# Graph layer on one core: Q made from y behind P, P scaled by two engines, and the last pair's work reordered

**Profile.** One profiled execution on the slowest core, in us unless ns is written; L12 is line 12 of the kernel. 1 busy time (PEld: TensorE's weight loads), 2 busy tenths in 40 slices (PEclk: granted clock), 3 DMA queues, 4 the chain that ended last, 5 costly groups with the idle time before them and its releaser, 6 DMA issues.

```text
span 1086.4 us, 21392 instructions
## 1 busy us (share of the span) xinstructions
PE 874.7 (81%) x5667; PEld 803.1 (74%) x5667; DVE 893.9 (82%) x3356; ACT 648.9 (60%) x2564; POOL 790.6 (73%) x845
## 2 busy tenths in 40 slices
PE   5995587988888888878888888888888788877764
PEld 3785577887878778777877778878788678767663
DVE  7876578788987998898898899799889789868874
ACT  3883555665765676667576566666666646454441
POOL 7774777777777777777777777777777777777760
PEclk9997667668796886798688688678878866766665
DMA  9984223233332333233333333323333333333320
GB/s 237 287 240 126 71 71 84 83 80 89 81 95 77 95 84 91 76 98 87 86 83 88 82 93 88 83 77 98 87 85 90 84 84 89 89 83 82 83 73 21
DMA packets 85545, 105.36 MB, mean 97 GB/s; under 512 B 27044, under 2 KB 67640, under 8 KB 85416
## 3 DMA queue, kind: packets, MB, share of 16 engines
q0 software_dynamic: 27616, 58.71, 20.5%
q1 hardware_dynamic: 56696, 45.01, 14.5%
q10 hardware_dynamic: 1104, 0.18, 0.1%
HBM read 90.95 MB, written 12.88 MB: 96 GB/s over the span
## 4 chain that ended last, share of the span: by engine, by line
POOL 54%; issue 20%; DVE 13%; PE 8%; DMA 3%; DVEq 1%; ACT 1%; SPq 0%; POOLq 0%; ACTq 0%
POOL gath L474 54%; DVE z L609 4%; PE agg_ps L1202 2%; DMA gath<-p_table,src_all 2%; DVE z L595 2%; PE pre_ps L1229 2%; PE agg_ps L912 1%; PE oht_ps L1214 1%; PE agg_ps L1235 1%; DVE nt L566 1%; DVE nt L564 1%; DVE onehot L491 1%; DVE z L544 1%; DVE nt L562 1%; DVEq L498 1%
## 5 line engine op out<-in xcount | busy, mean ns | idle before, releaser
L474 POOL DMA_INDIRECT gath<-p_table,src_all x767 | 725.6, 946 | 244.0 <-issue 230.6
L912 PE MATMUL agg_ps<-onehot,gel 128*128 128x80 f32 x1664 | 256.2, 311 | 89.8 <-ACT gel L780 85.1
L912 PEld LDWEIGHTS agg_ps<-onehot,gel 128*128 128x128 f32 x1664 | 237.0, 222 | 115.9 <-issue 70.2
L762 ACT ACTIVATE gel<-z 128x128 f32<-128x128 f32 x832 | 244.9, 299 | 81.1 <-DVE z L544 64.6
L780 ACT ACTIVATE gel<-z 128x512 f32<-128x512 f32 x208 | 129.1, 628 | 240.8 <-DVE z L595 240.2
L905 PE MATMUL pre_ps<-win_q,edge_t 128*128 128x128 f32 x1664 | 256.9, 323 | 13.2 <-ACT edge_t L747 7.9
L905 PEld LDWEIGHTS pre_ps<-win_q,edge_t 128*128 128x128 f32 x1664 | 249.4, 238 | 16.2 <-ACT edge_t L747 11.9
L609 DVE SCALAR_TENSOR_TENSOR z<-z,nt,agg_ps 128x128 f32<-128x128 f32 x832 | 254.9, 340 | 1.9
L544 DVE TENSOR_TENSOR z<-pre_ps,gath 128x512 f32<-128x512 f32 x192 | 125.5, 682 | 115.5 <-DMA gath<-p_table,src_all 112.6
L762 ACT ACTIVATION_READ_ACCUMULATOR gel<-z 128x1 f32 x832 | 158.4, 190 | 0.0
L893 PE MATMUL oht_ps<-ident_bf,onehot 128*80 128x128 bf16 x832 | 99.5, 291 | 68.1 <-DVE onehot L491 67.9
(11 more groups left out here) (122 smaller groups left out, 944.1 us busy)
## 6 DMA issues: line engine op xcount, KB each, us to landing
edge_t<-in_rbf_t SPq DMA_DIRECT2D x104, 128.0 KB
gath<-p_table,src_all POOLq DMA_INDIRECT x767
x_u<-in_x SPq DMA_DIRECT2D x51, 121.0 KB
out<-out_u SPq DMA_DIRECT2D x51, 121.0 KB
x_s<-in_x SPq DMA_DIRECT2D x12, 512.0 KB, 5.9
win_q<-q_table SPq DMA_DIRECT2D x104, 40.0 KB
p_table<-gel SPq DMA_DIRECT2D x12, 256.0 KB, 4.5
q_table<-gel SPq DMA_DIRECT2D x12, 256.0 KB, 5.5
```

The costliest lines, as they stand in the source:

```text
L474: pool.indirect_dma_start(out=gath[:, par, h, t, :], out_offset=None, in_=p_table, in_offset=bass.IndirectOffsetOnAxis(ap=(src_all[:, g * ...
L762: ins = nc.scalar.activation(gel[:, h, t, :], z[:, par, h, t, :], ACT.Square, accum_out=ssum[:, par, 2 * h * GT + t:2 * h * GT + t + 1])
L912: return nc.tensor.matmul(win_ps[:, h, 0:WIN], gel[:, h, t, :], onehot[:, slot, t, :], start=start, stop=(t == GT - 1), skip_group_check=True)
```

**Timings so far.**

- time, median of 3 (lowest to highest): 1086.01 us (1085.74 to 1086.38)
- the profiled execution: its own time; its span: 1088.28 us; 1086.4 us
- TensorE busy; weight loads: 874.7 us (81%); 803.1 us (74%)
- VectorE busy: 893.9 us (82%)
- ScalarE busy: 648.9 us (60%)
- GpSimd busy: 790.6 us (73%)
- first P gather starts; last starts: 95.5 us; 1053.7 us
- chain of work that ended last: GpSimd 54%, issue 20%, VectorE 13%, TensorE 8%

**Computes.**

```
h    = relu(layernorm(x))
xf   = layernorm(h @ ntm_w.T + ntm_b) * norm_g + norm_b            # 6250 x 128
ea   = edge_attr @ rtm_w.T + rtm_b                                 # 106250 x 128
pre  = concat(xf[src], xf[dst], ea) @ l1_w.T + l1_b                # 106250 x 128
m    = gelu(layernorm(pre) * ln_g + ln_b) @ l2_w.T + l2_b
agg  = segment_sum(m, dst, 6250)
out  = x + agg @ mtn_w.T
```

**Modification.** In the node stage's steps only P is made. Its four tiles of a chunk are scaled by two engines, two by ScalarE and two by VectorE. y is kept for all nodes, in the space of `acc`, the edge stage's accumulator. Behind the steps TensorE makes the late weights and then Q from the kept y; ScalarE scales nine of the 13 chunks of Q and VectorE four, and the stores of Q and the clearing of `acc` follow there. GpSimd's wait ahead of its gathers is for the stores of P, as before. The bias of Q goes through 16 rows of `win_q` that meet rows of ones in `edge_t`. VectorE makes the early weights after the first steps on the first chunk. In the edge stage the last pair but one is handled like the others. In the last pair the reciprocal root of the second group stands between the scalings of the first, and both groups' sums, copies and messages stand together at the end. The last result is stored through ScalarE's queue. The diff, cut to its core:

```diff
+
+Q_ON_DVE = (5, 7, 9, 11)
+Q_SLOTS = 2 * X_RING
...
         gel = sb("gel", [P, 2, GT, FEAT])
-        acc_u = sb("acc_u", [P, 2, UNIT])
+        acc_u = x_v[:, 0, 0:2 * UNIT].rearrange("p (s n) -> p s n", s=2)
...
-        pq_s = gel[:, :, :, :].rearrange("p s t f -> p s (t f)").rearrange("p s (c f) -> p s c f", c=CT)
+        p_s = gel[:, :, 0:CT, :]
+        q_s = x_s[:, :, :].rearrange("p t h -> p (t h)").rearrange("p (s t f) -> p s t f", s=Q_SLOTS, t=CT)
...
-            def late_pair(p, par):
-
+            def last_pair():
+
+                p, par = PAIRS - 1, 1
                 add_gathered(p, par, 0, True)
-                for h in range(2):
-                    one_hot(2 * p + 2 + h, (2 * par + h + 2) % 4, True)
                 for n in range(NT_STEPS):
                     rstd_step(p, par, 0, n)
-                normalise(p, par, 0, False)
                 for h in range(2):
                     add_sums(2 * p - 2 + h, h)
                 for h in range(2):
                     count_diagonal(2 * p + h, h, 2 * par + h)
+                if results:
+                    add_x_unit(dve, UNITS - 4, own_slot(UNITS - 4), 0)
                 add_gathered(p, par, 1, True)
-                for n in range(NT_STEPS):
-                    rstd_step(p, par, 1, n)
+                normalise(p, par, 0, True)
+                if results:
+                    add_x_unit(dve, UNITS - 3, own_slot(UNITS - 3), 0)
                 normalise(p, par, 1, False)
-                if results:
-                    add_x_unit(dve, p - UNIT_LAG, 1 - par, 0)
-
-            def last_pair():
-
-                p, par = PAIRS - 1, 1
-                for h in range(2):
-                    add_gathered(p, par, h, True)
-                    if h == 1:
-                        if results:
-                            add_x_unit(dve, UNITS - 3, own_slot(UNITS - 3), 0)
-                        add_last_messages(2 * p, 0)
-                    for n in range(NT_STEPS):
-                        rstd_step(p, par, h, n)
-                    normalise(p, par, h, False)
-                    if h == 0:
-                        for before in range(2):
-                            add_sums(2 * p - 2 + before, before)
-                        for now in range(2):
-                            count_diagonal(2 * p + now, now, 2 * par + now)
-                        if results:
-                            add_x_unit(dve, UNITS - 4, own_slot(UNITS - 4), 0)
+                add_last_messages(2 * p, 0)
                 add_last_messages(2 * p + 1, 1)
                 if results:
                     for u in range(UNITS - 2, UNITS):
...
             def pair(p, par, first, warm):
-                if isinstance(p, int) and p == PAIRS - 2:
-                    late_pair(p, par)
-                    return
...
             def last_pair():
 
@@ -868,11 +837,13 @@
                 squares(p, par, 0, False)
                 for h in range(2):
                     copy_sums(2 * p - 2 + h, h, True)
+                squares(p, par, 1, False)
                 gelu(p, par, 0)
-                squares(p, par, 1, False)
-                last_sums(2 * p, 0)
                 gelu(p, par, 1)
-                last_sums(2 * p + 1, 1)
+                for h in range(2):
+                    last_sums(2 * p + h, h)
+                if results:
+                    store_unit(act, UNITS - 1, own_slot(UNITS - 1), 0)
...
@@ -1004,18 +975,18 @@
                     messages(2 * p - 2 + h, h)
                 if results:
                     result_unit(pe, UNITS - 4, own_slot(UNITS - 4), 0)
+                    result_unit(pe, UNITS - 3, own_slot(UNITS - 3), 0)
                 for h in range(2):
-                    pe.wait_ge(agg_added, 2 * p + h)
+                    pe.wait_ge(agg_added, 2 * p)
                     for t in range(GT):
                         if t % HALF == 0:
                             pe.wait_ge(gelu_ready, 4 * p + 2 * h + 1 + t // HALF)
-                        ins = sum_tile(h, 2 * par + h, t, t == 0)
+                        ins = sum_tile(h, 2 * par + h, t, t == 0 and h == 0)
                     ins.then_inc(agg_ready, 1)
-                    if results and h == 0:
-                        result_unit(pe, UNITS - 3, own_slot(UNITS - 3), 0)
-                    pe.wait_ge(sums_copied, 2 * p + h + 1)
+                for h in range(2):
+                    pe.wait_ge(sums_copied, 2 * p + 2)
                     pe.wait_ge(diag_ready, 2 * p + 2)
-                    message(h, True)
+                    message(h, h == 0)
                 if results:
                     for u in range(UNITS - 2, UNITS):
                         result_unit(pe, u, own_slot(u), 0)
...
+        def wait_q_scaled(eng, c):
+
+            if c in Q_ON_DVE:
+                eng.wait_ge(q_by_dve, Q_ON_DVE.index(c) + 1)
+            else:
+                eng.wait_ge(q_by_act, sum(n not in Q_ON_DVE for n in range(c + 1)))
...
+        def yc_of(c, t, rows):
+            return acc[:, c * CHUNK + t * P:c * CHUNK + t * P + rows]
...
-                if is_step(k, LAG_PQ):
-
-                    pe.wait_ge(w_done, N_WEIGHTS)
...
                     pe.wait_ge(p_scaled, c + 1)
-                    pe.wait_ge(q_scaled, c + 1)
+                    pe.wait_ge(p_high_scaled, c + 1)
                     for t in range(tiles):
-                        for part in range(2):
-                            nc.tensor.matmul(pq_ps[0:rows, slot, part, t, :], yc_s[:, slot, t * P:t * P + rows],
-                                             ab_t[:, part * FEAT:(part + 1) * FEAT], start=True, stop=True)
+                        nc.tensor.matmul(pq_ps[0:rows, slot, t // 2, t, :], yc_of(c, t, rows), ab_t[:, 0:FEAT],
+                                         start=True, stop=True)
...
             over_steps(pe, step)
+            late_weights()
+            pe.wait_ge(p_high_scaled, FULL_CHUNKS + 2)
+            for c in range(CHUNKS):
+                tiles, rows = chunk_size(c)
+                if c >= 2:
+                    wait_q_scaled(pe, c - 2)
+                for t in range(tiles):
+                    ins = nc.tensor.matmul(pq_ps[0:rows, c % 2, 1, t, :], yc_of(c, t, rows), ab_t[:, FEAT:2 * FEAT],
+                                           start=True, stop=True)
+                ins.then_inc(q_ready, 1)
...
-                    for t in range(tiles):
-                        ins = nc.scalar.activation(pq_s[0:rows, 1 - slot, t, 0:FEAT],
-                                                   pq_ps[0:rows, 1 - slot, 0, t, :], ACT.Copy,
-                                                   scale=rs[0:rows, 1 - slot, 4, CT + t:CT + t + 1])
+                    for t in range(min(tiles, CT // 2)):
+                        ins = nc.scalar.activation(p_s[0:rows, 1 - slot, t, :], pq_ps[0:rows, 1 - slot, 0, t, :],
+                                                   ACT.Copy, scale=r_all[0:rows, c + LAG_PQ, CT + t:CT + t + 1])
                     ins.then_inc(p_scaled, 1)
...
-                    nc.scalar.activation(yc_s[:, 1 - slot, 0:n], y_ps[:, 0:n], ACT.Identity,
+                    nc.scalar.activation(acc[:, c * CHUNK:c * CHUNK + n], y_ps[:, 0:n], ACT.Identity,
...
             over_steps(act, step)
+            for c in range(CHUNKS):
+                if c in Q_ON_DVE:
+                    continue
+                tiles, rows = chunk_size(c)
+                act.wait_ge(q_ready, c + 1)
+
+                if c >= Q_SLOTS:
+                    act.wait_ge(q_out[c % Q_SLOTS], 16)
+                for t in range(tiles):
+                    ins = nc.scalar.activation(q_s[0:rows, c % Q_SLOTS, t, :], pq_ps[0:rows, c % 2, 1, t, :], ACT.Copy,
+                                               scale=r_all[0:rows, c + LAG_PQ, CT + t:CT + t + 1])
+                ins.then_inc(q_by_act, 1)
...
+                if is_step(k, 1):
+                    early_weights()
...
-                    dve.wait_ge(q_out[1 - slot], slot_loaded(c, 1 - slot))
-                    for t in range(tiles):
-                        ins = nc.vector.scalar_tensor_tensor(
-                            pq_s[0:rows, 1 - slot, t, FEAT:2 * FEAT], pq_ps[0:rows, 1 - slot, 1, t, :],
-                            rs[0:rows, 1 - slot, 4, CT + t:CT + t + 1], q_bias[0:rows, :], ALU.mult, ALU.add)
-                    ins.then_inc(q_scaled, 1)
+                    dve.wait_ge(p_out[1 - slot], slot_loaded(c, 1 - slot))
+                    if tiles == CT:
+                        for t in range(CT // 2, CT):
+                            ins = nc.vector.tensor_scalar(
+                                p_s[0:rows, 1 - slot, t, :], pq_ps[0:rows, 1 - slot, 1, t, :],
+                                r_all[0:rows, c + LAG_PQ, CT + t:CT + t + 1], None, ALU.mult)
+                        ins.then_inc(p_high_scaled, 1)
...
-                if is_step(k, 0):
-                    early_weights()
-                if is_step(k, 2):
-                    late_weights()
...
```

(133 more changed lines are left out.)

30 lines of the change are left out of this document (11 added, 19 removed).

**After the run.** The edit saved 0.64% of the run time.

The changed kernel takes 1079.09 us (median of 4, 1078.6 to 1081.15) against 1085.9 us before, a ratio of 0.9936 with a 95% interval of 0.9924 to 0.9949: about 7 us less. The profiled execution, shown here, was the slowest of the four (1081.15 us, span 1079.2 us); that of before was 2.3 us above its median as well, so a difference of two profiled executions is good to a microsecond or two only.

A forecast was written before the change was run, and what follows sets the result against it. The prediction took GpSimd's gathers to bound the edge stage, so the first gather's start and what follows the last count: 1086.0 - 9.5 (earlier first gather) - 2.5 (end) = 1074 us, range 1070 to 1080 us.

The forecast's parts named there:

- the way to slower that the forecast named: Edge pass: VectorE, not GpSimd, sets the pace, so the later first edge sum is never made up; 1090 us, slower 0.04.
- the new bound: Node-stage steps: with TensorE about 1 us shorter, ScalarE, giving up 0.6 us a chunk, bounds them; thirteen steps give about 8 us.
- the late weights and the clearing: Beginning of the kernel: taking this work off there was estimated to gain 2 to 3 us.
- The cap: Ahead of the first P gather: the gain can't pass the 10.3 us GpSimd waited, being busy gathering x before that.
- The step that failed: Last group's chain: interleaving hides twelve root steps, 2.4 us; with the second store queue, 2.5 us gained.
- The second store queue: End of the kernel: storing the last result through another queue, counted within the 2.5 us gain.
- The sum: Whole kernel: 1086.0 less 9.5 us at the start and 2.5 us at the end, giving 1074 us.

**Why the prediction was right, and where it was not.**

**The main cause: the first gather starts earlier because TensorE's steps are shorter.** The forecast was that GpSimd's gathers set the pace of the whole edge stage, so that the time follows the first gather. That held. The kernel went from 1085.9 to 1079.1 us while the first gather moved from 95.5 us to 88.3 us, and to 86.8 us in a second profiled execution. With the gathers held back until Q was stored, the first gather moved 15.9 us and the time 15.6 us, although the first edge sum came no later. This is also what ruled out the way to slower that the forecast named, that VectorE sets the pace and counts from its first sum: the first edge sum came 8.6 us later than before, and nothing was lost. The Trainium skill, "DMA: Bandwidth & Descriptors", "SWDGE vs HWDGE vs iDMA", says that a DMA started by GpSimd has its descriptors computed by software on GpSimd. The traces fit that: a gather occupies GpSimd 0.944 us with 0.30 us to the next.

**What shortened the steps.** The forecast took half of the P and Q matmuls off TensorE, 1 us a chunk, and two scalings off ScalarE, 0.6 us a chunk, and named ScalarE the new bound; 0.6 us times 13 gave 8 us. The size of a step was right: about 5.35 us before and 4.65 us after. The bound was not. With the matmuls of Q put back into the steps, unused, the kernel took 1085.2 us and a step 5.27 us: 6.1 us are lost again. ScalarE and VectorE kept their smaller load there, and it alone brought the first gather only 1.9 us forward. Whether TensorE's smaller load would have been enough without theirs was not tested. With P scaled by ScalarE alone the kernel took 1079.8 us and a step 4.8 us. So splitting P between two engines is worth only 0.1 to 0.2 us a step and under 1 us in all. The forecast had subtracted ScalarE's 0.6 us from the old step, but that step was TensorE's: from 45 to 68 us before, TensorE was busy for all of the 23.0 us and ScalarE for 21.2 us. ScalarE's own work in a step was 4.8 us with all of P, as the kernel with P on ScalarE alone shows, and so, by an estimate, 4.2 us with half. TensorE's was 5.27 to 5.35 us with the matmuls of Q, which take 0.9 to 1.0 us, and so about 4.3 to 4.4 us without them. Both are below the 4.65 us measured; what fills the rest, and which of the two is the bound now, stays open. That 0.6 us a step came out close to the measured 0.7 us was luck.

**The start gave less than counted.** The forecast gave 2 to 3 us to the late weights and the clearing, taken off the beginning. The first reciprocal of VectorE, which marks the first step, did come 3.0 us earlier (9.52 against 12.48 us), but the second only 0.5 us (15.30 against 15.80): the early weights, 2.3 us of VectorE's work, had only moved from ahead of the first to behind it. The clearing of the accumulator, 5.4 us, had been hidden for the most part. Without it VectorE waits 6.2 us for the first chunk of x and begins on it at 7.12 in place of 7.69 us. The lead was 1.3 us at the fourth reciprocal and 0.5 us at the fifth (31.53 against 32.01), because VectorE waited 1.8 us for the fifth chunk of x, with the transfers nearly full. At the sixth it was 1.0 us in the execution whose clock stayed at full. The other 7.7 us of that execution's lead at the first gather came from the shorter steps behind it. Loading the edge lists later took the wait for the fifth chunk away and still cost 3 us (1082.0 us), because the stores of P then waited 3 us for their turn. So that wait can't be removed for nothing by moving these loads; other orders were not tried.

**The cap held, and was nearly reached.** The forecast let the gain ahead of the first P gather be no more than the 10.3 us that GpSimd had waited for P, because it is busy gathering x until then, to 85.2 us in the kernel before. In the changed kernel's second profiled execution the last gather of x ends at 85.7 us and the first P gather starts at 86.8 us. That is 4.1 us behind the issue of the last store of P (82.65 us), just as before (91.45 and 95.51 us), so it still follows that store, with about 1 us left to win. 9.5 us were counted and 8.7 us show between the two traces.

**The step that failed: 2.5 us gained at the end.** The new order of the last pairs costs time. With the old order put back the kernel took 1077.6 us, against 1079.0 us; in two traces whose last gathers both start at 1043.2 us the end is at 1075.6 us with the old order and at 1076.6 us with the new one. The medians' intervals against before overlap, so the size, 1.0 to 1.4 us, is less sure than the sign, and that there is no gain of 2.5 us is clear. The two traces laid side by side show where the time goes; the parts of the new order were not run one by one. First, in the last pair but one the order of its own had let VectorE scale the first group while the second's rows were still coming; handled like the others, VectorE stands idle for them, 4.9 to 6.3 us in six traces, and comes to the last pair 1.5 us later. The forecast did not price this. Then interleaving hides the root steps, which the forecast had at 2.4 us: the last pair is 2.7 us shorter up to the last scaling, where the new order is 1.17 us ahead. Last, both groups' messages and window adds now stand behind that scaling, and at the last window add the new order is 0.99 us behind. This end costs 2.2 us, where the forecast had allowed less than one. The second store queue, which the forecast counted in with the 2.5 us, gained nothing: from the last sum of results to the end it is 6.1 us with either order.

The sum, 1074 us, was thus 5 us too low, inside its range of 1070 to 1080 us: 3.5 to 4 us from the end, and the rest, 1 to 1.5 us, from the start. With the old order put back, what is left of the change took 8.5 us off the time (1077.6 us against 1086.1 us beside it), where 9.5 us were counted.

**What to carry to other kernels.**

Where one engine runs without a pause from its first instruction to its last, look for what its first instruction waits for, and make only that ahead of it; the rest may follow if there are buffers enough to cover it (here buffers for 40 us of gathers covered 24 us). A mark that comes earlier shows no gain if work was only moved behind it: compare the next marks too. To tell which of two nearly full engines is the bound, subtract from each engine's own work in a step and compare what is left, and not from the step that the other had set. When a serial chain at the end is regrouped, price what now comes behind its last link, and the waits that the old order had filled with work.

**What the runs showed of the hardware.**

TensorE's granted clock can differ between two executions of the same kernel over the same work. In one it fell to 0.60 and 0.55 of full (1.2 GHz for most of 4 us) after a stretch of 2 us in which TensorE was busy for 0.82 us; in the other, with 0.80 us, it stayed at 1.00 (2.4 GHz). In the 2 us before those TensorE had been busy for 1.30 us in the first and 1.71 us in the other. The first gather came 1.5 us later in the first. The Trainium skill, "TensorE: Matmul & The Clock Gate", "What's actually happening", says that the throttled state is the default and that activity releases it. The fall after idle time agrees with that; whether the busier 2 us are what spared the second execution stays open.

GpSimd's gathers kept their pace, 0.94 to 0.95 us each and 0.30 us between, whether the transfers around them were full (share 0.98 at 20 to 60 us in the kernel before) or a third full in the edge stage (0.32 at 200 to 1000 us). Only the last one or two gathers of x took longer in some traces, 1.15 and 1.46 us.
